# Where the seventh tile of the attention's weighted sums is cut between two PSUM banks: 125 and 4 columns, or 64 and 65

### What is the reference?

```python
x = x + tanh(g_xattn[0]) * xattn(layernorm(x), ctx, mask)   # 16 heads, 8 key heads of 128
x = x + tanh(g_ffn[0]) * ffn(layernorm(x))                  # 8 experts of 176, top 2, and a shared one of 352

# in xattn
scores = jnp.einsum('bhtd,bhsd->bhts', q, k) / scale
attn = jax.nn.softmax(jnp.where(mask, scores, -jnp.inf), axis=-1)
out = jnp.einsum('bhts,bhsd->bhtd', attn, v)
return out.transpose(0, 2, 1, 3).reshape(B, T_text, N_HEADS * HEAD_DIM) @ Wo
```

### What does the change do?

`CUT` is the number of columns of the seventh tile that lie in bank 0, after the 387 columns of the first three tiles. It goes from 512 - 3 x 129 = 125 to 64. The rest of the tile, 4 columns before and 65 after, lies in bank 1. So each of the tile's three products per chunk (high with high, high with low, low with high) is made as two matmuls of 64 and 65 (or 64 and 64) columns where it was 125 and 4 (or 125 and 3). In `normalise` ScalarE copies 64 columns of this tile where it was 125, VectorE 64 where it was 3. The number of instructions is the same.

```diff
-CUT = 512 - 3 * VC
+CUT = 64
...
-                s = nc.scalar.activation(o_f[:, 6, 0:CUT], o_ps[:, 0, 3 * VC:], ACT.Copy, scale=rden[:, 6:7])
+                s = nc.scalar.activation(o_f[:, 6, 0:CUT], o_ps[:, 0, 3 * VC:3 * VC + CUT], ACT.Copy, scale=rden[:, 6:7])
```

### What did one profiled run look like?

How to read it: one execution, slowest core, us unless ns; L and a number is a source line. 1 busy time by engine, 2 the same in 40 slices (tenths; PEclk the granted TensorE clock), 3 DMA queues, 4 the chain that set the end, 5 groups by cost and what they waited for, 6 DMA issues and landing times.

```text
span 1610.3 us, 35933 instructions
## 1 busy us (share of the span) xinstructions
PE 1526.5 (95%) x15036; PEld 1145.2 (71%) x15036; DVE 1208.1 (75%) x2664; ACT 991.8 (62%) x1409; POOL 974.5 (61%) x490
## 2 busy tenths in 40 slices
PE   6799999999999999999999999999999999999978
PEld 5377777775667777786567777778566777777645
DVE  6788888845888888873788888884578888887255
ACT  5677777765157777774317777776414777777311
POOL 0588888861048888893007888887102888888300
PEclk9799999999999999999999999999999999999979
DMA  9112222211012222231002222221100222220000
GB/s 326 57 56 65 59 75 59 71 30 44 1 36 64 67 69 56 56 68 51 6 1 67 56 62 61 75 59 33 56 1 24 61 70 65 71 56 19 7 0 12
DMA packets 85186, 87.45 MB, mean 54 GB/s; under 512 B 58656, under 2 KB 76288, under 8 KB 85024
## 3 DMA queue, kind: packets, MB, share of 16 engines
q1 hardware_dynamic: 79456, 79.65, 18.0%
q10 hardware_dynamic: 5568, 5.51, 1.2%
HBM read 70.46 MB, written 1.84 MB: 45 GB/s over the span
## 4 chain that ended last, share of the span: by engine, by line
PE 82%; DVE 10%; ACT 3%; issue 2%; DMA 1%; POOL 0%; POOLq 0%; DVEq 0%; SPq 0%
PE o_ps L1058 27%; PE sc_ps L1036 24%; PE sc_ps L959 14%; PE a_ps L1010 7%; PE a_ps L959 4%; DVE sc_ps L790 2%; ACT p_f L530 2%; DVE xn L733 2%; DVE o_f L772 1%; PE o_ps L1010 1%; PE a_ps L1014 1%; DMA p_f<-in_x 1%; DVE stats L695 1%; PE sc_ps L974 1%; DVE xn L708 1%
## 5 line engine op out<-in xcount | busy, mean ns | idle before, releaser
L428 POOL TENSOR_TENSOR p_hl<-p_f,p_hl 125x896 f16<-125x896 f32 x384 | 720.3, 1890 | 441.6 <-ACT p_f L530 438.2
L1058 PEld LDWEIGHTS o_ps<-keys,p_hl 125*128 125x128 f16 x9216 | 546.9, 97 | 88.6 <-POOL p_hl L428 21.1
L1058 PE MATMUL o_ps<-keys,p_hl 125*128 125x129 f16 (+4 forms) x9216 | 577.2, 213 | 11.7 <-ACT o_f L542 7.6
L1036 PE MATMUL sc_ps<-q_all,keys 128*125 128x448 f16 x2304 | 543.5, 357 | 14.3 <-ACT p_f L530 14.3
L790 DVE SCALAR_TENSOR_TENSOR sc_ps<-sc_ps,mask_c,shift_b 125x896 f32<-125x896 f32 x384 | 444.2, 1157 | 96.2 <-PE sc_ps L1036 84.4
L525 ACT ACTIVATE p_hl<-sc_ps 125x896 f16<-125x896 f32 x384 | 352.2, 917 | 257.5 <-DVE sc_ps L790 257.4
L733 DVE CUSTOM_DVE_ANT_0 xn<-a_ps,mask_b 128x500 f32<-128x500 f32 x609 | 395.1, 673 | 73.2 <-PE a_ps L1010 50.2
L1036 PEld LDWEIGHTS sc_ps<-q_all,keys 128*125 128x125 f16 x2304 | 296.2, 137 | 124.4 <-ACT p_f L530 25.9
L530 ACT ACTIVATE p_f<-sc_ps 125x896 f32<-125x896 f32 x384 | 351.0, 914 | 0.0
L1010 PE MATMUL a_ps<-keys,q_all 128*128 128x500 f16 x609 | 230.4, 380 | 7.2 <-DVE maxes L733 2.8
L634 ACT ACTIVATE p_f<-sc_ps 128x448 f32<-128x448 f32 x56 | 30.4, 543 | 198.3 <-PE sc_ps L959 198.3
(11 more groups left out here) (141 smaller groups left out, 1286.2 us busy)
## 6 DMA issues: line engine op xcount, KB each, us to landing
ct_f<-in_ctxT SPq DMA_DIRECT2D x32, 750.0 KB, 4.2
c_f<-in_ctx SPq DMA_DIRECT2D x32, 750.0 KB
mask_u<-in_maskT SPq DMA_DIRECT2D x32, 187.5 KB
q_all<-in_wqT SPq DMA_DIRECT2D x2, 1024.0 KB, 9.3
keys<-in_wo SPq DMA_DIRECT2D x2, 1024.0 KB, 10.8
p_f<-in_x ACTq DMA_DIRECT2D x4, 448.0 KB, 3.7
xg<-in_x ACTq DMA_DIRECT2D x4, 448.0 KB, 3.6
out<-xg ACTq DMA_DIRECT2D x4, 448.0 KB, 3.2
```

The source lines that it names most:

```text
L428: nc.gpsimd.tensor_tensor(p_hl[0:SP, k % NPB, 1, :], p_f[0:SP, k % 2, :], p_hl[0:SP, k % NPB, 0, :], ALU.subtract).then_inc(p_ready, 1)
L1036: mm = nc.tensor.matmul(sc_ps[k % 2][0:SP, a, 0:HALF], ct[u][kp][:, keys_k], q_all[:, b % GB, qp, a * HALF:(a + 1) * HALF], start=n_pass = ...
L1058: mm = nc.tensor.matmul(o_ps[:, bank, at:at + c1 - c0], p[:, q], cv[u][0:SP, k, c + c0:c + c1], start=k == 0 and t in (0, 3) and n == 0, s ...
```

### How long did it take before?

| | |
|---|---|
| median of 3 runs | 1613.3 us (1612.35 to 1615.92) |
| profiled execution | 1612.01 us, span 1610.3 us |
| PE (TensorE matmuls) busy | 1526.5 us, 95% |
| PEld (TensorE weight loads) busy | 1145.2 us, 71% |
| DVE (VectorE) busy | 1208.1 us, 75% |
| ACT (ScalarE) busy | 991.8 us, 62% |
| POOL (GpSimd) busy | 974.5 us, 61% |
| granted TensorE clock, mean | 0.988 |

### Did it help?

New time over old: 0.9885, so faster.

The kernel with the even cut took 1595.43 us (median of 4 runs, 1594.94 to 1597.08), beside 1612.82 us (1612.16 to 1615.92) for the kernel before. The medians are 17.4 us apart. The ratio estimated from all the runs, 0.9885 with a 95% interval of 0.9873 to 0.9897, makes it 18.5 us less, with 16.6 to 20.5 as its interval; the forecast was 1588 us, 25 less, with a range of 1580 to 1599.

What follows compares the result with a forecast made beforehand. The prediction took TensorE to bound the kernel away from the groups' borders: 1613.3 us, less 31 for the weighted sums, plus 4 for the batch borders, given as 1587 and stated as 1588 us, range 1580 to 1599.

Steps and rivals of the forecast that it cites:

- TensorE bounds the kernel between the borders, so what it saves comes off the time: Away from the groups' borders TensorE is busy 78.54 of 80 us, so its savings mostly come off the time, 384 times.
- A piece of 4 columns costs some 30 ns: In the seventh tile's pairs of 125 and 4 columns, the 4-column matmul costs some 30 ns instead of 4.
- No weight load holds up pieces of 64 and 65 columns, which take 29 ns: In the weighted sums, short matmuls cost their columns plus 2.5 ns, so 64 or 65 columns take 29 ns.
- The rival that would have left the pair at 83 ns: Second weight load can't hide behind 64 columns; with VectorE's longer piece adding 2 us, 1615 us; chance of slower 0.03.
- The even cut saves 80 ns per weighted sum: Each of 384 weighted sums gets 60 to 95 ns shorter, say 80: 31 us in all.
- The batch border costs about 0.13 us in each of 28 places: VectorE's longer piece, some 55 ns, and one weighted sum's lost saving cost about 0.13 us in 28 borders, 4 us.
- ScalarE's shorter piece: At the batch border ScalarE's piece shrinks from 125 to 64 columns, some 30 ns.
- The sum: 1613.3 - 31 + 4 was given as 1587 us, and the forecast stated as 1588 us.

### Why was the prediction right, with one term too large?

The main cause of the gain is that a matmul of 3 or 4 columns cost TensorE 29 to 30 ns, about as much as one of 64. The seventh tile's six matmuls took 250 ns per weighted sum with pieces of 125 and 4 columns and 189 ns with 64 and 65, for the same columns, weights and number of instructions. With the narrow pieces taken out of eleven chunks in twelve, the kernel fell to 0.9818 of its time, 29 us, about what 352 x 3 pieces at 29 ns come to (31); with a cut into 96 and 33 columns the 33 took 28 to 30 ns again, and the kernel 0.993 of its time instead of 0.9885.

- **TensorE bounds the kernel between the borders, so what it saves comes off the time.** Right. A border is where a batch's finished sums are normalised before the next batch's may begin. The ten weighted sums of a batch away from it gave 27.140 - 26.519 = 0.621 us, 62 ns each, and their own matmuls had become 61 ns shorter.
- **A piece of 4 columns costs some 30 ns.** Right: 29 to 30 in the trace. The Trainium skill, "TensorE: Matmul & The Clock Gate", section "Back-to-back issue gap", puts matmuls of 1 to 64 columns at a common floor of about 25 ns; the traces agree for 3, 4, 32, 33 and 56 columns, with 26 to 30 ns, but not at 64, where it is 29 or 32.
- **No weight load holds up pieces of 64 and 65 columns, which take 29 ns.** This is half right and holds the step that failed. The rival that would have left the pair at 83 ns did not come about: a pair takes 62 to 64. But two of the six pieces took 29 and the others 32 to 34, a sum of 189 ns where six times 29 are 174.
- **The even cut saves 80 ns per weighted sum.** Too large: it saved 62 on average. Of the 18 ns between, 15 are those of the step above: six pieces at 29 ns would have saved 250 - 174 = 76 where 61 were saved. The rest lies in what stands behind a sum, which the forecast didn't look at: the first matmul of the scores gained 4 ns where it follows directly, and a matmul of 500 columns lost 3 or 4 where it comes first. The forecast had come to its 80 from another side, the sum's measured length less columns plus 2.5 ns for each matmul, and that method charges the narrow pieces with what others cost: the six matmuls of 128 columns take up to 60 ns where 128 / 2.4 + 2.5 is 56, and the first behind the scores 61. 384 x 18 ns are the 7 us that the forecast counted too much.
- **The batch border costs about 0.13 us in each of 28 places.** Right. From the start of a batch's last weighted sum to that of the next one's second, 8.226 us before and 8.230 after: the savings of two sums came to nothing, 0.13 us per border, 3.6 us in all. One was lost in TensorE's idle time, and the other was used up by VectorE's piece, which grew from 210 to 276 ns, 66 where the forecast had 55. With VectorE's piece put back to 3 columns and ScalarE's to 125, the border took 8.165 us and the kernel 0.9867 of its time.
- **ScalarE's shorter piece.** It was put at some 30 ns and left out of the sum. It became 49 ns shorter (378 to 329), and is worth nothing: TensorE's wait for it went away, and another in the same place, for GpSimd's product, took over (7.6 us in all for the first before, 10.9 instead of 4.0 for the second after).
- **The sum.** 1613.3 - 31 + 4 is 1586, not 1587 as the forecast has it, which changes nothing. With the measured terms it is 384 x 0.062 = 23.8, less 3.6: 20.2 us. In the two traces the time from a group's first scores to its last weighted sum, added up over the four groups, differs by 19.5 us. The runs show 18.5 by the ratio, and its interval, 16.6 to 20.5, holds both. The granted clock, on which the forecast was silent, moves a kernel by as much from one execution to the next: 13 executions of the kernel before took 1611.99 us at a mean clock of 0.988 to 1618.79 at 0.984, and one low stretch where the feed-forward part begins cost 1.8 us. But at a mean clock of 0.987 both, the times were 1613.40 and 1594.94 us, 18.5 apart, so whether the clock makes the difference between 20.2 and 18.5 stays open.

### What carries over to other kernels?

When a tile is divided over two banks, no matmul should be left far below 64 columns if TensorE is the bound: here such a piece cost 27 to 30 ns, whether it held 3 columns or 33, and evening out 125 and 4 into 64 and 65 gave 20 ns per pair. Price it by distances between starts, matmul by matmul and by what stands in front; an ideal rate taken from the whole charges the narrow ones with what the others cost. A saving on the engine that bounds the kernel is worth nothing where that engine waits for a chain elsewhere, so count the borders, and look which of two parallel copies there is on the chain before columns are moved between them.

### What did the runs show of the hardware that was not expected?

- A short piece right before the scores lengthens their first step, and the weight load seems to be why. The scores' first weights are 125 columns of 128 rows, and their load has a record of 137 ns against 98 for those of the weighted sums. The distance behind the first scores matmul was 219 ns after a piece of 4 or 33 columns, 215 after 65 and 192 after 125. With the last piece's own 29, 33 and 54 ns that makes 246 to 248 in every case, so the width of that last piece cost nothing. Other matmuls that follow the last piece go by the record of their load too: L1018 (128 columns in fp32), with a load of 142 ns, takes 144 ns behind 4 columns and 115 behind 125, while L1010 (500 columns in fp16), with one of 97 ns, takes 210 and 214. No run changed the load alone, so the reason is argued and not shown.
- At the floor's edge a matmul costs a little more than its columns say: in the even cut the pieces of 64 columns took 29 or 32 ns and those of 65 columns 33 or 34, while 56 columns took 26. Whether the load of 128 weights or the issue of the matmul itself makes the floor of 26 to 30 ns wasn't tried, since every matmul here brings a load of its own.
- The clock of the same kernel differs by chance from one execution to the next: 13 executions of the kernel before had mean clocks of 0.984 to 0.988 and times of 1618.79 to 1611.99 us. Each low stretch at the groups' ends was 3.4 us at 0.5; the one read here began just after TensorE had stood mostly idle while VectorE worked (0.50 us busy in the 2 us from 400). The kernel before stood as idle at the same place (0.84 and 0.55 us busy in the 2 us from 402 and from 404), and its clock stayed at 1.00.
